# Three fp32r products for the RWKV projections, one activation table, variance on ScalarE, and a new order of TensorE's work

## Chip, cores, metric

One core of one Trainium2 chip. The metric is the device time of one execution in microseconds (us). The engines are TensorE (PE; its weight loads are listed as PEld), VectorE (DVE), ScalarE (ACT), GpSimd (POOL) and SyncE (SP, which issues most DMAs).

## What is computed

Two transformer layers on x of shape (8, 256, 256), each with a layer norm after attention and after the feed-forward part. Layer 0: an RWKV attention, then 8 experts of which each token takes 2. Layer 1: linear attention, then a ternary feed-forward part.

```
shifted = x moved by one token, first row 0
xk = x * mix_k + shifted * (1 - mix_k)          (same for v and r)
k, v, r = xk @ Wk.T, xv @ Wv.T, xr @ Wr.T
per token: out = (e1 * num + e2 * v) / (e1 * den + e2)
           num, den, max <- decayed by exp(w), the new token added
x = layernorm(x + (sigmoid(r) * out) @ Wo.T)
logits = x @ gate_w.T;  two largest, softmax over the two
x = layernorm(x + weighted sum of the two experts)
x = layernorm(x + linear attention(x));  x = layernorm(x + ternary ffn(x))
```

## The kernel before

The kernel is written engine by engine: each engine has its own program, which runs strictly in the order in which it is written, and the engines wait for one another through semaphores (`wait_ge`, `then_inc`). There is no scheduler. The work has three stages.

**Stage A** is the RWKV attention and the routing, one batch element ("block") of 256 tokens at a time, 8 blocks. It is written as slots: in slot `s` (`a_slot(s)`, lines 490, 861 and 1194) TensorE projects block s+1, VectorE and ScalarE run the recurrence of block s, block s-1 is normalised, and block s-2 is routed. All tiles of the recurrence lie in one SBUF tensor, `arena`, so the profile names most of them `arena`.

- TensorE, slot s: transposition of the normalised x1 of block s-2 (`turn_x1`), keys of block s+1 (`project`, kp_mm), logits of s-2, attention output of s-1, values of s+1, ranks of s-2, receptance (gate) of s+1. A projection (line 413) is 8 fp32 products of 128x128 by 256 columns; the token mixing is folded into two scaled copies of each weight in `wA`. A fp32 product stands in the trace as two matmul records.
- VectorE, slot s: `exponents(s)` (lines 1084 to 1093: maximum, scan, then the arguments eB, eA, eC of three exponentials), `finish_y(s-1)`, `states(s)` (bv, line 1104; scans den and num, lines 1107 and 1110), `choose(s-2)` (lines 1133 to 1158), `residual(s-1)` (line 1175, then bn_stats and bn_aggr, lines 1047 and 1051), `outputs(s)` (lines 1118 to 1126), `positions(s-2)` (lines 1164 to 1170).
- GpSimd, slot s: routing weights, the normalisation's scale and shift (`deviation`, lines 1566 to 1577) and the scatter of x1 rows into expert regions in DRAM (4 indirect DMAs a block). SyncE loads x of block s+2.

**Stage B** runs 39 tiles of 128 tokens through the experts (from about 117 us), **stage C** the second layer (from about 240 us). Neither is changed, but both start when what stands before them has ended.

## Time and profile before

| | |
|---|---|
| median of 3 runs | 407.81 us (407.49 to 408.16) |
| profiled execution | 410.51 us, its span 408.6 us |
| first fp32 projection begins | 4.79 us |
| VectorE begins `exponents` of block 0, block 7 | 9.97 us, 105.20 us |
| first product of stage B's tiles | 117.01 us |
| granted TensorE clock, mean over the span | 0.973 |

Times are of one execution. "Busy" is the time in which at least one instruction of the engine runs; instructions overlap by up to 0.09 us on VectorE and 0.14 us on ScalarE, so what an instruction costs its engine in a row is the distance from its start to the next start, a little under its duration. A group of n instructions is written xn. In the shapes, 510 is 2x255 columns. A word in brackets gives the wait before a row and what ended it.

### The profile page before, as it was taken

The page shows a single profiled execution, that of the slowest core. Times are in us where ns is not written, and L with a number is a line of the kernel's source. Part 1 is how long each engine was busy: PE and PEld are TensorE (multiplying, and loading weights), DVE is VectorE, ACT ScalarE, POOL GpSimd, SP SyncE. Part 2 cuts the span into 40 slices and gives each one's busy share as a digit, 9 for nine tenths or more (in the row PEclk, how much of TensorE's full clock was granted, in tenths as well). Part 3 has the DMA queues.
Part 4 walks back from the last instruction along what each step waited for, and adds up shares of the span by engine and source line. Part 5 has one row for each costly group of instructions (what it writes and reads, how often), then busy time and mean ns, then how long its engine had stood idle before and what let it go on. Part 6 is the DMA issues. An engine that isn't in the chain of part 4 may idle for free.

```text
span 408.6 us, 7333 instructions
## 1 busy us (share of the span) xinstructions
PE 373.9 (92%) x2234; PEld 325.4 (80%) x2234; DVE 293.4 (72%) x774; ACT 208.7 (51%) x435; POOL 129.6 (32%) x226
## 2 busy tenths in 40 slices
PE   8999999999858999999999858999999999999781
PEld 8888888888747776777777656898999899999680
DVE  4978999999975455797453265686969687886642
ACT  5474577557745333455335322556555645645451
POOL 2002355544645500002301077435344340401111
PEclk9999999999979999999999987999999999999987
DMA  7842864301133456533431132102020200000000
GB/s 219 279 173 86 121 219 136 104 33 53 52 90 118 134 178 199 163 107 100 131 116 52 53 91 65 53 1 77 2 79 2 77 29 2 26 2 26 2 26 26
DMA packets 28565, 35.75 MB, mean 87 GB/s; under 512 B 3696, under 2 KB 25712, under 8 KB 28272
## 3 DMA queue, kind: packets, MB, share of 16 engines
q1 hardware_dynamic: 19696, 21.78, 18.0%
q0 software_dynamic: 3072, 8.39, 6.3%
q10 hardware_dynamic: 5760, 5.12, 3.6%
q8 instruction: 19, 0.31, 0.4%
q14 instruction: 18, 0.15, 0.1%
HBM read 22.83 MB, written 12.45 MB: 86 GB/s over the span
## 4 chain that ended last, share of the span: by engine, by line
PE 47%; DVE 28%; ACT 8%; issue 7%; POOL 7%; DMA 1%; SPq 0%; ACTq 0%; POOLq 0%; DVEq 0%
PE bank L400 18%; PE bank L547 10%; PE bank L568 8%; DVE st L1047 4%; POOL arena L1638 3%; POOL nm L1575 2%; PE bank L527 2%; PE bank L557 2%; PE bank L736 2%; DVE arena L1107 2%; PE bank L410 2%; DVE arena L1110 2%; POOL rs L1572 2%; DVE arena L1481 2%; ACT arena L798 1%
## 5 line engine op out<-in xcount | busy, mean ns | idle before, releaser
L400 PE MATMUL bank<-arena 128*128 128x256 f32 (+2 forms) x576 | 116.6, 357 | 1.7 <-issue 0.7
L400 PEld LDWEIGHTS bank<-arena 128*128 128x128 f32 x576 | 99.8, 190 | 14.8 <-DVE arena L1463 2.0
L798 ACT ACTIVATE arena<-bank 128x256 f32<-128x256 f32 (+1 forms) x118 | 45.5, 422 | 45.7 <-PE bank L568 30.1
L547 PE MATMUL bank<-gu,arena 128*128 x156 | 53.9, 469 | 0.0
L1570 POOL TENSOR_TENSOR ve<-mv,eps 128x2 f32<-128x2 f32 x32 | 6.8, 213 | 145.4 <-DVE mv L1051 143.6
L803 ACT ACTIVATE arena<-arena,nm,rs 128x256 f32<-128x256 f32 x48 | 26.2, 596 | 38.5 <-POOL nm L1575 38.4
L568 PE MATMUL bank<-dn,arena 96*128 x156 | 41.1, 386 | 4.6 <-DVE arena L1261 3.8
L1638 POOL DMA_INDIRECT arena<-yg,ypos x32 | 31.3, 977 | 38.9 <-DMA yg<-arena 30.5
L1261 DVE COPY arena<-bank 96x256 f32<-96x256 f32 x39 | 16.3, 419 | 36.1 <-PE bank L557 32.6
L568 PEld LDWEIGHTS bank<-dn,arena 96*128 96x128 f32 x156 | 28.6, 190 | 14.8 <-issue 6.9
L1610 POOL DMA_INDIRECT xg<-x,pos x32 | 34.3, 1073 | 14.6 <-issue 7.3
L547 PEld LDWEIGHTS bank<-gu,arena 128*128 128x128 f32 x156 | 27.1, 194 | 8.5 <-issue 0.5
L964 ACT ACTIVATE arena<-bank 128x512 f32<-128x512 f32 (+2 forms) x32 | 15.6, 488 | 25.0 <-PE bank L400 21.4
L887 ACT ACTIVATE arena<-bank 128x176 f32<-128x176 f32 x39 | 12.3, 315 | 30.8 <-PE bank L547 30.0
L400 PE MATMUL bank<-x_hi,w1q 128*128 128x256 f32 x96 | 26.5, 307 | 1.5 <-ACT x_hi L798 1.5
L1445 DVE SCALAR_TENSOR_TENSOR arena<-arena,bank 128x512 f32<-128x512 f32 (+2 forms) x32 | 17.8, 556 | 12.5 <-ACT arena L964 12.0
L681 PE MATMUL bank<-w3q,fh 128*128 128x256 f32 x96 | 24.2, 305 | 1.4 <-DVE fh L1453 0.8
L1575 POOL TENSOR_SCALAR nm<-mv,rs 128x1 f32<-128x1 f32 x64 | 24.5, 395 | 3.2
L1572 POOL TENSOR_TENSOR rs<-ve,neghalf 128x2 f32<-128x2 f32 x32 | 23.9, 748 | 2.5
L400 PE MATMUL bank<-x_lo,w1q 128*128 128x256 f32 x96 | 24.5, 287 | 0.0
L803 ACT ACTIVATE x<-x,nm,rs 128x256 f32<-128x256 f32 x16 | 8.7, 592 | 28.1 <-POOL nm L1575 28.1
L400 PE MATMUL bank<-x_lo,w2q 128*128 128x256 f32 x80 | 20.7, 288 | 0.0
(211 smaller groups left out, 864.1 us busy)
## 6 DMA issues: line engine op xcount, KB each, us to landing
arena<-xg SPq DMA_DIRECT2D x39, 128.0 KB, 2.0
yg<-arena ACTq DMA_DIRECT2D x39, 128.0 KB
arena<-in_xT SPq DMA_DIRECT2D x8, 256.0 KB
x<-in_x SPq DMA_DIRECT2D x8, 256.0 KB, 4.7
out<-arena SPq DMA_DIRECT2D x8, 256.0 KB
gu<-in_w_gate SPq DMA_DIRECT2D x1, 1408.0 KB, 7.8
gu<-in_w_up SPq DMA_DIRECT2D x1, 1408.0 KB, 7.2
dn<-in_w_down SPq DMA_DIRECT2D x11, 128.0 KB, 5.2
```

What stands on the lines that cost most here:

```text
L400: last = pe.matmul(dst, l, r, start=i == 0, stop=i == len(pairs) - 1)
L547: last = pe.matmul(bank[BANK_GU[i % 2]][:, 0:2 * F], xtT[:, i % 2, chunk(k)], w[:, :, k, :, bass.ds(e, 1), :], start=k == 0, stop=k == KC - 1)
L568: last = pe.matmul(bank[BANK_Y][:, 0:C], hT[0:HALF, i % 2, q, :], dn[0:HALF, q, bass.ds(e, 1), :], start=q == 0, stop=q == 1)
L681: last = pe.matmul(halves(7)[:, t, :], l[:, p % 2, i, chunk(t)], w3q[:, f, :], start=f == 0 and t == 0 and q == 0, stop=f == NF - 2 and q ...
L798: return act.activation(dst, src, ACT.Copy)
L803: last = act.activation(dst[:, t, :], src[:, t, :], ACT.Identity, bias=nm[:, i, t:t + 1], scale=rs[:, i, t:t + 1])
L1047: last = dve.bn_stats(st[:, i, t, :], dst[:, t, :])
L1445: dve.scalar_tensor_tensor(f, f, 1.0, times, ALU.add, ALU.mult).then_inc(fx_ok, 1)
L1572: pool.tensor_tensor(rs[:, i, :], ve[:, i, :], neghalf[:, :], ALU.pow).then_inc(dev_step, 1)
L1575: last = pool.tensor_scalar(nm[:, i, t:t + 1], mv[:, i, t, 0:1], rs[:, i, t:t + 1], -1.0, ALU.mult, ALU.mult)
L1610: pool.indirect_dma_start(out=xg, out_offset=bass.IndirectOffsetOnAxis(ap=pos[:, n, j:j + 1], axis=0), in_=x1[:, n, :], in_offset=None).th ...
L1638: pool.indirect_dma_start(out=yy[b % 2][:, t, j, :], out_offset=None, in_=source, in_offset=bass.IndirectOffsetOnAxis(ap=ypos[:, n, j:j + ...
```

## The change

All of it is in stage A and its tail.

- **Projections** (`project`): each fp32 product becomes three fp32r products, high x high, high x low, low x high. Weights and x are split into a high part (ScalarE: `weights_high`, `xs_high`) and a low part (VectorE: `weights_low`, `xs_low`), for the weights once, for x once per block. The split weights lie in tensors that are used later (kv, fh, fl, w1q, w3q).
`xs_high(s+2)` is placed behind `keys(s+1)`. The normalisation of block s-2 moves to the head of the slot. `spread` computes mean and variance of x1 (two small copies, two Square with `accum_out`).
- **VectorE**: bn_stats and bn_aggr go for blocks 0 to 5; the residual addition becomes two instructions with `accum_out`; the two halves of each scan become one; `xs_low(s+2)` is placed between `finish_y` and `states`; the casts `sel` and `pos`, and `gap`, leave its slot (`pos` goes to GpSimd). The reciprocal is released by the last instruction of `outputs` instead of its second.
- **Start**: weights are scaled and split in pieces by both engines; the 2048-column memset of `dn` moves behind the splits, still ahead of block 0's `exponents`.
- **TensorE's slot**: keys, transposition, values, logits, output, ranks, gate.

```diff
 def project(b, j, dst, done):
     if j == 0:
-        pe.wait_ge(in_xsb[b % 2], 16 * (b // 2 + 1))
+        pe.wait_ge(xsl_ok, b + 1)
...
-            (wA[:, j, lag * KC + k, chunk(d)], s[:, k, 1 - lag:1 - lag + T])
-            for k in range(KC) for lag in range(2)])
+            pair for k in range(KC) for lag in range(2)
+            for pair in split([w[j][:, lag * KC + k, chunk(d)] for w in (wA_hi, wA_lo)],
+                              [s[b % 2][:, k, 1 - lag:1 - lag + T] for s in (xs_hi, xs_lo)])])
...
 # TensorE, a_slot
+    project(new, 0, halves(0), kp_mm)
     turn_x1(old)
-    project(new, 0, halves(0), kp_mm)
+    project(new, 1, halves(1 + new % 2), vp_mm)
     logits(old)
     output(now)
-    project(new, 1, halves(1 + new % 2), vp_mm)
     rank(old)
     project(new, 2, halves(3), rp_mm)
...
 # ScalarE
+def xs_high(b):
+    act.wait_ge(in_xsb[b % 2], 16 * (b // 2 + 1))
+    past(act, rp_mm, b - 1)
+    copy(xs_hi[b % 2][:, :, 1:], xs[b % 2][:, :, 1:]).then_inc(xsh_ok, 1)
...
+def gate_exponentials(s):
     act.wait_ge(carg_ok, s + 1)
     act.activation(eC[:, :, :], eC[:, :, :], ACT.Exp).then_inc(cexp_ok, 1)
     act.wait_ge(rp_mm, s + 1)
-    past(act, z_ok, s)
-    act.activation(gate[:, :, :], halves(3), ACT.Tanh, scale=0.5).then_inc(gate_ok, 1)
+    past(act, d_ok, s)
+    stepped(act.activation(gate[:, :, :], halves(3), ACT.Relu, bias=floor[:, :]))
+    act.activation(gate[:, :, :], gate[:, :, :], ACT.Exp, bias=floor[:, :], scale=-1.0).then_inc(gate_ok, 1)
...
+def spread(b):
+    act.wait_ge(r_ok[0], b + 1)
+    act.activation(mv[:, 0, :, 0], total[:, :], ACT.Copy, scale=1.0 / C)
+    stepped(act.activation(less[:, :], total[:, :], ACT.Copy, scale=-1.0 / (C * ROOT)))
+    for t in range(NT):
+        last = act.activation(squares[:, t, :], x1[:, NT * b + t, :], ACT.Square, bias=less[:, t:t + 1],
+                              scale=1.0 / ROOT, accum_out=mv[:, 0, t, 1:2])
+    last.then_inc(mv_ok[0], 1)
...
 # ScalarE, a_slot
+    normalise_x1(old)
+    exponents_high(s)
     copy_x1T(old)
-    exponentials(s)
+    gate_exponentials(s)
     keys(new)
-    gaps(old)
-    normalise_x1(now)
-    act.preload_act_table_set("natural_log_exp_and_others")
+    xs_high(s + 2)
+    odds(old)
+    spread(now)
     reciprocal(s)
...
 # VectorE
+def xs_low(b):
+    dve.wait_ge(xsh_ok, b + 1)
+    dve.tensor_tensor(xs_lo[b % 2][:, :, 1:], xs[b % 2][:, :, 1:], xs_hi[b % 2][:, :, 1:].bitcast(F32),
+                      ALU.subtract).then_inc(xsl_ok, 1)
...
     exponents(s)
     finish_y(now)
+    if s + 2 < B:
+        xs_low(s + 2)
     states(s)
```

What ScalarE executes in one slot, first before (from the copy of x1T, `bank5`, to the exponential that ends the reciprocal; `bank3` holds the gate, `bank0` the keys):

```order
L798 ACTIVATE arena<-bank5 128x512
L835 ACTIVATE arena<-arena 128x2x255
L840 ACTIVATE arena<-arena,wdec 128x255 x2
L843 ACTIVATE arena<-arena 128x512
L846 ACT_TABLE_LOAD
L846 ACTIVATE arena<-bank3 128x512
L798 ACTIVATE arena<-bank0 128x2x256
L824 ACTIVATE arena<-bank0,vec 128x256 x2
```

and in the changed kernel, from the first exponential of the slot (L866) on:

```order
L866 ACTIVATE arena<-arena 128x2x255
L871 ACTIVATE arena<-arena,wdec 128x255 x2
L807 ACTIVATE arena<-bank5 128x512
L876 ACTIVATE arena<-arena 128x512
L879 ACTIVATE arena<-bank3,floor 128x512
L880 ACTIVATE arena<-arena,floor 128x512
L807 ACTIVATE arena<-bank0 128x2x256
L855 ACTIVATE arena<-bank0,vec 128x256 x2
L807 ACTIVATE x3_hi<-arena 128x2x256
```

The table load is gone, the gate is two instructions, and a ninth row, the copy of x into its high part (`xs_high`, here into `x3_hi`), stands at the end of the run.

On VectorE, at the same place of the slot, before (from the argument of eC to the first scans):

```order
L1093 TENSOR_TENSOR arena<-arena 128x512
L1098 TENSOR_TENSOR arena<-arena 128x512
L1104 TENSOR_TENSOR arena<-arena,bank 128x2x255
L1107 SCALAR_TENSOR_TENSOR arena<-arena 128x255 x2
L1110 SCALAR_TENSOR_TENSOR arena<-arena 128x255 x2
```

and in the changed kernel:

```order
L1174 TENSOR_TENSOR arena<-arena 128x512
L1179 TENSOR_TENSOR arena<-arena 128x512
L1141 TENSOR_TENSOR x_lo<-arena,x_hi 128x2x256
L1185 TENSOR_TENSOR arena<-arena,bank 128x2x255
L1188 SCALAR_TENSOR_TENSOR arena<-arena 128x511
L1191 SCALAR_TENSOR_TENSOR arena<-arena 128x511
```

L1141 is `xs_low`, which waits for the ninth row of ScalarE above; the two scans and everything else of the slot stand behind it. (The names drop the number of the buffer here: `x_hi` is `x3_hi`.)

## Rows read from the trace of the kernel before

**Rows 1.** The page, part 1: busy time, share of the span, instructions
```profile
PE 373.9 (92%) x2234; PEld 325.4 (80%) x2234; DVE 293.4 (72%) x774; ACT 208.7 (51%) x435; POOL 129.6 (32%) x226
```

**Rows 2.** Windows: one period, 13.71 us; busy time by engine, granted clock
```profile
core 0: us, PE busy (x) PEld busy (x) DVE busy (x) ACT busy (x) POOL busy (x), PEclk, DMA share, GB/s
...
63.59:77.30 13.71, 13.71 (x73) 12.18 (x72) 13.26 (x38) 9.14 (x17) 6.86 (x10) 1.00 0.46 146
```

**Rows 3.** Timeline of ScalarE: start, duration, instruction, [wait before it <- what ended it]
```profile
77.03 1.09 ACT L803 ACTIVATE x<-x,nm,rs 128x256 f32<-128x256 f32 x2 [4.48 <-POOL nm L1575]
```

**Rows 4.** Timeline of VectorE, one period: start, duration, instruction
```profile
65.63 0.69 DVE L1091 TENSOR_TENSOR arena<-arena 128x510 f32<-128x510 f32 x1
...
68.06 0.68 DVE L1104 TENSOR_TENSOR arena<-arena,bank 128x510 f32<-128x510 f32 x1
68.85 1.27 DVE L1107 TENSOR_TENSOR_SCAN arena<-arena 128x255 f32<-128x255 f32 x2
...
72.61 0.69 DVE L1175 TENSOR_TENSOR x<-bank,x 128x512 f32<-128x512 f32 x1
73.33 0.75 DVE L1047 BATCH_NORM_STATS2 st<-x 128x6 f32<-128x256 f32 x2
...
74.28 0.65 DVE L1118 TENSOR_TENSOR arena<-arena,bank 128x512 f32<-128x512 f32 x1
...
77.00 0.19 DVE L1168 TENSOR_REDUCE pos_f<-hot_row 128x4 f32<-128x32 f32 x1
...
77.30 0.69 DVE L1084 TENSOR_TENSOR arena<-arena 128x512 f32<-128x512 f32 x1
```

**Rows 5.** Timeline of ScalarE, the same period
```profile
67.41 0.62 ACT L835 ACTIVATE arena<-arena 128x510 f32<-128x510 f32 x1
67.92 0.90 ACT L840 ACTIVATE arena<-arena,wdec 128x255 f32<-128x255 f32 x2
68.72 0.62 ACT L843 ACTIVATE arena<-arena 128x512 f32<-128x512 f32 x1
69.36 1.28 ACT L846 ACT_TABLE_LOAD   x1
70.65 0.60 ACT L846 ACTIVATE arena<-bank 128x512 f32<-128x512 f32 x1
...
71.62 0.84 ACT L824 ACTIVATE arena<-bank,vec 128x256 f32<-128x256 f32 x2
```

**Rows 6.** Timeline of TensorE: eight fp32 products, then two fp32r products of stage C
```profile
61.88 3.70 PE L400 MATMUL bank<-arena 128*128 128x256 f32 x16
...
300.81 0.28 PE L400 MATMUL bank<-x_lo,w1q 128*128 128x256 f32 x1
300.93 0.28 PE L400 MATMUL bank<-x_hi,w1q 128*128 128x256 f32 x1
```

**Rows 7.** Timeline of all engines, the start; last line: VectorE, block 7
```profile
1.51 1.76 DVE L1062 MEMSET dn<- 16x2048 f32 x1 [0.39 <-issue]
...
3.62 0.91 ACT L813 ACTIVATE arena<-raw_kvr,vec 128x256 f32<-128x256 f32 x2 [0.71 <-DMA raw_kvr<-in_Wk]
...
4.79 17.51 PE L400 MATMUL bank<-arena 128*128 128x256 f32 x80
...
9.97 0.69 DVE L1084 TENSOR_TENSOR arena<-arena 128x512 f32<-128x512 f32 x1 [1.93 <-ACT arena L824]
...
20.56 0.69 DVE L1084 TENSOR_TENSOR arena<-arena 128x512 f32<-128x512 f32 x1
...
105.20 0.68 DVE L1084 TENSOR_TENSOR arena<-arena 128x512 f32<-128x512 f32 x1
```

**Rows 8.** TensorE's two waits, the window behind them, and fp32 products in a later one
```profile
114.73 0.40 PE L468 MATMUL bank<-seen,ones 128*128 128x16 f32 x2 [1.92 <-DVE seen L1156]
...
116.70:120.10 3.40, 2.52 (x7) 1.69 (x8) 3.30 (x8) 2.36 (x6) 2.53 (x5) 0.50 0.42 117
...
245.15 1.91 PE L400 MATMUL bank<-wo,arena 128*128 128x256 f32 x4
```

## Prediction before the run

> **What bounds the kernel now.** I read the page first, then the windows of one period of stage A, then the timelines of single engines, with the waits that their rows name; the change is all in stage A. TensorE is busy for 92% of the span, VectorE for 72% [rows 1]. In one period of stage A, 13.71 us long, TensorE is busy all the time and VectorE 13.26 us, ScalarE only 9.14 [rows 2]. VectorE's slots start that far apart, and in its timeline no row of such a slot names a wait [rows 4]. So **two engines are full**, and VectorE sets the beat by its own work. ScalarE has time over: its normalisation waits 4.48 us for GpSimd [rows 3]. Two things are to be seen in this. Work taken from TensorE alone brings nothing. And VectorE never waits for ScalarE, though ScalarE pays for table loads, since the exponentials come before VectorE has to have them: eB ends at 68.03, bv starts at 68.06 [rows 4, 5].
>
> **TensorE, part by part.** A projection is now 16 matmul records in 3.70 us [rows 6], of which some 0.25 is the tail of the last record, so 0.43 us for each of 8 fp32 products. A fp32r product of the same 256 columns starts 0.12 us after the one before it [rows 6], and three times eight of them make 2.88. Three projections save 3 x 0.57 = 1.7 us in a slot, which leaves TensorE about 12.1 us of work. This is no gain by itself.
>
> **VectorE's own work in a slot**, from 13.71. The statistics go: 0.95 (from 73.33 to 74.28). The cast of the positions and the wait ahead of it: 0.2 of the 0.30 between 77.00 and 77.30. The two casts and the gap in `choose` lie in waits for the results before them: nothing. The residual in two pieces of 256 instead of one of 512 costs what it cost, 0.72 (72.61 to 73.33) [rows 4]. One scan for two saves an instruction's overhead in three places, some 0.06 each, and in `outputs` an instruction that waited for its predecessor no longer does, 0.12: 0.3 in all. `xs_low` is a new subtraction of 512 columns: 0.61, as the others (four such instructions, lines 1091 to 1098, fill the 2.43 us from 65.63 to 68.06) [rows 4]. Sum: 13.71 - 0.95 - 0.2 - 0.3 + 0.6 = 12.8 to 12.9.
>
> The accumulated outputs have no row here. From below they cost nothing, from above each a whole small instruction, 0.19 (the reduction at 77.00): 0 to 0.4 for two on VectorE, the same on ScalarE; I take 0.1, as the data are read anyway. The Trainium skill (VectorE: DVE Perf Modes, section "Two Vector instructions with no wait between them") says that an operation with an accumulator output is two instructions, the operation and the read of the accumulator. That speaks for the upper end; no run here shows it yet.
>
> **The wait that the change adds.** `xs_low(s+2)` on VectorE waits for `xs_high(s+2)` on ScalarE, which stands last in ScalarE's run from eB over the gate and the keys. Behind `xs_low`, in VectorE's order, stand bv, both scans, and with them the choice, the residual, the outputs and the next slot's arguments; TensorE's next keys wait for them too. ScalarE can begin eB only when VectorE has written its argument, 0.69 + 0.04 after the start at 65.63. Its run, start to start [rows 5]: eB 0.51 (67.41 to 67.92), eA 0.80 (to 68.72), copy of x1T from PSUM 0.48 (as the copy of the keys: two such starts between 70.65 and 71.62), eC 0.54 (0.62 less the overlap), Relu 0.60 and 0.04 to its end, since the Exp waits for it, Exp 0.54, kS 0.48, kU 0.71, and `xs_high` to its end 0.63. Sum 5.3. So `xs_low` starts 0.73 + 5.3 + 0.04 = 6.1 us after the start of eB's argument. VectorE has only eA's and eC's arguments and `finish_y` to do meanwhile, and is free after 2.43 us (65.63 to 68.06) [rows 4]. **It stands for 3.7 us in every slot with an `xs_low`**, s = 0 to 5.
>
> The slot is then 12.8 + 3.7 = **16.5 us**, against 13.7. Could something be later still at ScalarE's head, where the normalisation now stands before eB? From the residual's end, `spread` takes 1.6 (two small copies, an estimate of 0.2 each from the 0.19 of the reduction at 77.00, and two Squares like the normalisation's pair, 1.09 [rows 3]), GpSimd 2.7 as now (from 74.28, about where the aggregates end, to 77.03 [rows 3, 4]), the normalisation 1.1: 5.4. VectorE needs from the residual's end to the end of eB's argument 2.4 for the outputs, 0.4 for the positions, 2.0 and 0.7 for the maximum, scan and argument: 5.5. They arrive together, so nothing is added.
>
> **The table loads.** Two loads of 1.28 us go from ScalarE's slot [rows 5]. In the new ring above ScalarE's part is work, not loads, so they give nothing more than is in it. By the rows a load costs 1.29 us from its start (69.36) to the next instruction (70.65). The Trainium skill (ScalarE: Activation LUTs, "What ACT_TABLE_LOAD costs") puts a switch at about 2.66 us with a drain; the trace does not agree, and since the loads are off VectorE's path before, either figure leaves my sum as it is.
>
> **The start.** Now TensorE begins at 4.79 and VectorE `exponents` of block 0 at 9.97. In the changed kernel ScalarE loads its table only after the vector DMA: the first scaling at about 4.1 instead of 3.62. Four scalings of 0.41 to 0.46 (0.91 for two [rows 7]), VectorE's four low parts mostly behind them, 1.4, and `xs_low(0)`, 0.7: TensorE starts at 8.0. Keys at 8.0 + 2.9 + 0.2; kS and kU 1.2, `xs_high(1)` 0.6, `xs_low(1)` 0.7: 13.6. Then VectorE does the memset of `dn`, 1.76 [rows 7], and the two of `pick`, 0.35, before `exponents(0)`: 15.7. **+5.7 us.** If the cover of that memset were used (VectorE waits for the keys anyway), 2 us of it would not be there; but it stands behind `xs_low(1)`.
>
> **The sum.** Slot 0 was 10.59 long (9.97 to 20.56) [rows 7]; it gets 0.6 - 0.3 and a wait of 3.8 (no `finish_y` to cover, no x1T to copy): 14.7. Slot 1, without choice, by the same parts 14.2. Slots 2 to 5: 4 x 16.5 = 66.0. Slot 6 has no `xs_low`: 12.7. Together 107.6 from `exponents(0)` to `exponents(7)`, where it is 105.20 - 9.97 = 95.2 now: **+12.4**. In the last block the reciprocal starts two VectorE instructions later (0.6 and 0.7), and the gate's second instruction and the normalisation of block 5 stand ahead on ScalarE: **+2.2** for what stage B waits for. Stages B and C are unchanged and follow.
>
> **TensorE's clock.** Before, the clock fell to its lower level, 1.2 GHz (0.50 granted), after TensorE had waited 1.92 us before a pair of ranks and then again for the first tile: the window from 116.70 has 0.50, with 2.52 us busy of 3.40 [rows 8]. At that level four fp32 records take 1.91 us, where sixteen take 3.70 at 2.4 GHz [rows 6, 8]: twice as long. In the changed slot TensorE has 12.1 us of work in 16.5, and its wait of about 4.4 us lies in one piece ahead of the ranks, more than twice the 1.92. So I expect the clock to fall in many slots. What follows is gate and keys, 5.8 us at the full level, then the transposition that ScalarE's copy waits for; the slack there is about 0.6 us. A stretch at the lower level that holds 1.7 us of full-speed work costs 1.7 - 0.6 = 1.1 a slot; in four slots **+4**. Bounds: 0, if the fall lies over the wait itself, and (3.4 - 0.6) x 4 = 11, with 2 for the first projection, 13.
>
> 5.7 + 12.4 + 2.2 + 4 = **+24 us**. The profiled execution took 410.5 us with a span of 408.6, 2.7 above the median of the runs; I put the difference on the median, 407.8: **432 us**. A measurement of this kernel can tell about 0.2%, 0.8 us, from no change.
>
> **Rivals.**
> 1. *The same ring, with the clock up*: TensorE's products at full rate still all lie in slack. 428 us. For it: no row shows how the clock takes one wait of four microseconds between stretches of continuous work. 0.33.
> 2. *The clock in the ring*: every slot slow for gate, keys and transposition, +13 instead of +4: 441. The Trainium skill (TensorE: Matmul & The Clock Gate, "HAM oscillation") tells of kernels where a wait repeated in every iteration brings the slow clock in every iteration; by that rule this rival is the right one, and the trace's one fall in stage A's end agrees as far as it goes. 0.14.
> 3. *Faster: VectorE does not stand at `xs_low`.* The place is that one wait; its price is 3.7 us six times, and it decides: if the wait is under 0.3 us, the slots 0 to 7 take 107.6 - 22.2 = 85.4 us, TensorE (12.1) and VectorE (12.8) set the beat, and the whole is 5.7 - 9.8 + 2.2 = -2: 406 us. It needs ScalarE's run to end 3.4 us sooner than I add it up from its rows. Against it: that run is a chain in one engine's order, and its head waits for VectorE. 0.05.
> 4. *No change*: the wait is half as long and the start overlaps better, 408. 0.03.
>
> **Chances.** Forecast, ring with some slow stretches, 0.45; the rivals as given. Slower 0.92; same 0.02; faster 0.06, which is rival 3 and a part of rival 4. The range takes in rival 1 with a start 2 us and slots 0.4 us shorter (423) and rival 2 (441).
>
> **What would show it.** Right: in VectorE's timeline a wait of 3 to 4 us before the subtraction of `xs_low` in six slots, named as released by ScalarE; a period of 16 to 17 us; `exponents(0)` at 15 to 18 us, `exponents(7)` near 125; no table load in stage A; a wait of over 3 us on TensorE before the ranks. Wrong: a period below 14 us, or VectorE without waits, or a period over 15 us whose waits end on GpSimd or on `spread`. The clock term is read from the granted clock of the slots: at 1.00 throughout, 428 was right.

## The result, and the profile of the changed kernel

The changed kernel takes **436.66 us** (median of 4 runs, 435.93 to 437.74), the kernel before 407.8. The ratio is 1.071, with a 95% interval from 1.0685 to 1.0734: slower, as forecast (432 us), by 4.7 us more than forecast and inside the range (423 to 441). The profiled execution took 436.85 us, its span is 435.0 us.

The first two lines below are the page's busy times and its list of the granted clock, for [rows 1]; TensorE's busy share fell from 92% to 87% and VectorE's from 72% to 67%, while their busy times are nearly what they were (TensorE 2.7 us more, VectorE 0.2 less). ScalarE has 3.3 us more and GpSimd 9.8, and both are busy for under half of the span. What grew on the two full engines is idle time.

```profile
PE 376.6 (87%) x2426; PEld 336.0 (77%) x2426; DVE 293.2 (67%) x747; ACT 212.0 (49%) x484; POOL 139.4 (32%) x240
...
PEclk8996989898897589999999999799999999999986
```

One period of stage A as a window (columns: the stretch and its length, busy time and instructions by engine, granted clock, DMA share, GB/s), for [rows 2]. A period was 13.71 us with VectorE busy for 13.26; it is 17.43 with VectorE busy for 12.51. So the change did relieve VectorE, and the period is longer by more than it was relieved:

```profile
65.39:82.82 17.43, 13.87 (x97) 13.31 (x96) 12.51 (x31) 9.70 (x24) 8.43 (x13) 0.89 0.13 45
```

The timeline of VectorE in it (start, duration, instruction, in brackets the wait ahead of it and what ended it), for [rows 4], where no row had a bracket. Everything up to `xs_low` is back to back, then VectorE stands for 4.65 us, then it is back to back again to the next slot:

```profile
65.39 0.68 DVE L1167 TENSOR_TENSOR arena<-arena 128x512 f32<-128x512 f32 x1
...
67.36 0.71 DVE L1172 TENSOR_TENSOR arena<-arena 128x510 f32<-128x510 f32 x1
...
69.19 0.68 DVE L1179 TENSOR_TENSOR arena<-arena 128x512 f32<-128x512 f32 x1
74.52 0.69 DVE L1141 TENSOR_TENSOR x_lo<-arena,x_hi 128x512 fp32r<-128x512 f32 x1 [4.65 <-ACT x_hi L807]
75.13 0.68 DVE L1185 TENSOR_TENSOR arena<-arena,bank 128x510 f32<-128x510 f32 x1
...
79.75 0.42 DVE L1262 SCALAR_TENSOR_TENSOR x<-bank,x 128x256 f32<-128x256 f32 x1
80.10 0.08 DVE L1262 DVE_READ_ACCUMULATOR x<-bank,x 128x1 f32 x1
...
82.82 0.68 DVE L1167 TENSOR_TENSOR arena<-arena 128x512 f32<-128x512 f32 x1
```

The timeline of ScalarE over that wait, for [rows 5]. The table loads are gone. There is one run from the normalisation to `xs_high`, with a single gap, and `x_hi` is its last instruction. The head of the run waited for GpSimd (`nm`), not for VectorE:

```profile
67.43 1.09 ACT L812 ACTIVATE x<-x,nm,rs 128x256 f32<-128x256 f32 x2 [0.95 <-POOL nm L1667]
68.43 0.62 ACT L866 ACTIVATE arena<-arena 128x510 f32<-128x510 f32 x1
68.95 0.89 ACT L871 ACTIVATE arena<-arena,wdec 128x255 f32<-128x255 f32 x2
70.30 0.60 ACT L807 ACTIVATE arena<-bank 128x512 f32<-128x512 f32 x1 [0.46 <-PE bank L423]
70.79 0.62 ACT L876 ACTIVATE arena<-arena 128x512 f32<-128x512 f32 x1
71.32 0.68 ACT L879 ACTIVATE arena<-bank,floor 128x512 f32<-128x512 f32 x1
72.03 0.73 ACT L880 ACTIVATE arena<-arena,floor 128x512 f32<-128x512 f32 x1
72.66 0.58 ACT L807 ACTIVATE arena<-bank 128x512 f32<-128x512 f32 x1
73.14 0.83 ACT L855 ACTIVATE arena<-bank,vec 128x256 f32<-128x256 f32 x2
73.85 0.64 ACT L807 ACTIVATE x_hi<-arena 128x512 fp32r<-128x512 f32 x1
```

The waits by pairs from 20 to 140 us (engine and line, what it waited for: us in total, times, longest). The two buffers of `xs_low` together stand for six waits and 26.1 us; TensorE stands before the ranks in four slots, for 2.4 us in slot 2 and about 3.5 in slots 3 to 5, because the ranks wait for VectorE's choice, which stands behind `xs_low`:

```profile
DVE xT_lo L1141 <- ACT xT_hi L807: 13.4, 3, 4.8
PE bank L479 <- DVE seen L1238: 13.0, 4, 3.6
DVE x_lo L1141 <- ACT x_hi L807: 12.7, 3, 4.7
```

The start, for [rows 7], from the timelines of ScalarE (first two rows), TensorE (one) and VectorE (four). The table is loaded only after the vectors; TensorE begins at 8.63 us, at the lower clock; VectorE's memset of `dn` stands behind `xs_low(1)`; `exponents(0)` begins at 18.43 us, where it began at 9.97:

```profile
3.06 1.28 ACT L818 ACT_TABLE_LOAD   x1 [3.06 <-DMA vec<-in_vecs]
...
4.46 0.49 ACT L825 ACTIVATE kv_hi<-raw_kvr,vec 128x256 fp32r<-128x256 f32 x1
...
8.63 0.58 PE L413 MATMUL bank<-xT_hi,kv_hi 128*128 128x256 f32 x1 [3.17 <-DVE xT_lo L1141]
...
6.30 0.48 DVE L1133 SCALAR_TENSOR_TENSOR kv_lo<-raw_kvr,vec,kv_hi 128x256 fp32r<-128x256 f32 x1 [1.54 <-ACT kv_hi L827]
...
15.21 0.69 DVE L1141 TENSOR_TENSOR x_lo<-arena,x_hi 128x512 fp32r<-128x512 f32 x1 [2.94 <-ACT x_hi L807]
16.26 1.76 DVE L1155 MEMSET dn<- 16x2048 f32 x1 [0.36 <-issue]
...
18.43 0.69 DVE L1167 TENSOR_TENSOR arena<-arena 128x512 f32<-128x512 f32 x1
```

**Where the 26.4 us of span went.** `exponents(0)` to `exponents(7)` took 95.23 us before and 113.67 now: +18.4. The six waits at `xs_low` add 26.1, 4.35 on average, and 7.7 us come back in the rest of the slots, most of it VectorE's own work, which went from 13.7 us a slot to 12.7. The start takes +8.5. From `exponents(7)` to the end it is -0.5. The last sum hides something: up to the last product of the last tile of stage B it is +1.7 (127.85 us after `exponents(7)` against 126.18), and the rest of the program is 2.2 us shorter (175.1 against 177.2). That rest took 174.0 to 176.2 us in the profiled executions of all eleven experiments, with the same stage C; the one of before is the long one, as its 410.5 us against a median of 407.8 also says. Up to the end of stage B the loss is 28.6 us, and the medians differ by 28.9.

### The profile page after: what moved, and what is told of

Same layout as the page of the kernel before. It is cut to its first block, busy times and chain, and to the rows that moved or that the text cites. A ratio compares the mean times of both kernels' runs of the same rounds, so it can differ in the third digit from the quotient of the medians.

```text
span 435.0 us, 7770 instructions
## 1 busy us (share of the span) xinstructions
PE 376.6 (87%) x2426; PEld 336.0 (77%) x2426; DVE 293.2 (67%) x747; ACT 212.0 (49%) x484; POOL 139.4 (32%) x240
## 4 chain that ended last, share of the span: by engine, by line
PE 50%; DVE 25%; ACT 12%; issue 7%; POOL 4%; DMA 1%; ACTq 0%; POOLq 0%; DVEq 0%
PE bank L413 22%; PE bank L556 9%; PE bank L577 8%; DVE st L1103 4%; PE bank L423 2%; PE bank L745 2%; PE bank L690 2%; PE bank L566 2%; PE bank L536 2%; DVE arena L1191 2%; DVE arena L1573 2%; POOL nm L1667 2%; ACT arena L807 2%; DVE arena L1566 1%; DVE arena L1475 1%
## 5 line engine op out<-in xcount | busy, mean ns | idle before, releaser
L1662 POOL TENSOR_TENSOR ve<-mv,eps 128x2 f32<-128x2 f32 x32 | 7.8, 242 | 160.7 <-DVE mv L1107 108.3
L413 PE MATMUL bank<-arena 128*128 128x256 f32 (+2 forms) x192 | 37.9, 344 | 5.9 <-DVE arena L1179 4.4
L413 PEld LDWEIGHTS bank<-arena 128*128 128x128 f32 x192 | 31.4, 215 | 10.2 <-DVE arena L1179 4.6
L413 PE MATMUL bank<-x_hi,w1q 128*128 128x256 f32 x128 | 37.2, 315 | 1.5 <-ACT x_hi L807 1.5
L413 PE MATMUL bank<-x_lo,w1q 128*128 128x256 f32 x128 | 34.9, 297 | 0.0
L413 PEld LDWEIGHTS bank<-x_hi,w1q 128*128 128x128 f32 x128 | 26.1, 204 | 1.8 <-ACT x_hi L807 1.7
L1664 POOL TENSOR_TENSOR rs<-ve,neghalf 128x2 f32<-128x2 f32 x32 | 25.8, 807 | 2.5
L1667 POOL TENSOR_SCALAR nm<-mv,rs 128x1 f32<-128x1 f32 x64 | 25.5, 413 | 3.2
L413 PEld LDWEIGHTS bank<-x_lo,w1q 128*128 128x128 f32 x128 | 26.3, 206 | 0.0
```

Of the source, the lines that this page charges most:

```text
L413: last = pe.matmul(dst, l, r, start=i == 0, stop=i == len(pairs) - 1)
L1664: pool.tensor_tensor(rs[:, i, :], ve[:, i, :], neghalf[:, :], ALU.pow).then_inc(dev_step, 1)
L1667: last = pool.tensor_scalar(nm[:, i, t:t + 1], mv[:, i, t, 0:1], rs[:, i, t:t + 1], -1.0, ALU.mult, ALU.mult)
```

## Experiments

Three explanations stood against each other. Theory R: VectorE stands at `xs_low` because ScalarE's run ends with `xs_high`, and everything else follows from it. Theory C: the slow clock costs it. Theory S: it is ScalarE's and GpSimd's added work. The second question was what the start costs, the third whether a version beats both kernels. "Steady slots" are those between `exponents(3)` and `exponents(6)`.

**1. late_low: only the place of `xs_low`.**

```diff
-                if s + 2 < B:
-                    xs_low(s + 2)
                 states(s)
                 if 0 <= old:
                     choose(old)
+                if s + 2 < B:
+                    xs_low(s + 2)
```

> The changed kernel with one thing moved: VectorE subtracts xs_low(s+2) behind states and choose of the slot instead of ahead of bv and the scans. The same work, the same table, the same order on ScalarE and TensorE. Theory R (the ring: VectorE stands 4.35 to 4.73 us at xs_low behind ScalarE's xs_high, six times): the wait at xs_low is under 0.3 us in every slot, the slots from exponents(2) on are 12.7 to 13.0 us apart instead of 17.4, the six waits less what TensorE's own 12 us and the start put in their place are worth 22 to 26 us, the whole takes 411 to 415 us, and the clock stays up in the slots since TensorE no longer waits over 3 us before the ranks. Theory C (the slow clock is the cause and the wait a symptom, since TensorE's late transposition makes ScalarE late): the wait goes to the next place where VectorE needs TensorE or ScalarE, the slots stay above 16 us and the time above 430. Theory S (ScalarE's added work, the accumulating Squares, the two scalings and the normalisation behind GpSimd, sets the slot): ScalarE is busy for only 9.7 of 17.4 us but in a chain; the slots stay at 16 us or more with waits that end on the normalisation; above 428.

Measured 413.07 us; ratio to before 1.0154 (1.0116 to 1.0192). Steady slots of 13.03 to 13.05 us, the six waits gone. VectorE and its new period, from the timeline and the windows:

```profile
66.23 0.17 DVE L1240 TENSOR_TENSOR seen<-seen,hots 128x8 f32<-128x8 f32 x1
66.31 0.71 DVE L1141 TENSOR_TENSOR x_lo<-arena,x_hi 128x512 fp32r<-128x512 f32 x1
...
70.35:83.40 13.05, 12.41 (x99) 12.00 (x98) 12.50 (x31) 9.46 (x24) 8.91 (x13) 1.00 0.12 42
```

23.6 of the 28.9 us that the change had lost come back by one move, with no instruction added or left out. Theories C and S expected over 428. The clock is at its upper level in the steady slots without anything done about it, so the slow clock in these slots was a consequence of the wait. TensorE is busy for 12.4 us of the slot; I had forecast 12.1 for its work.

**2. mid_low: halfway.** The same two lines stand behind `states(s)`, ahead of `choose`.

> The changed kernel with VectorE's xs_low(s+2) behind states (bv and two scans, 3.5 us from the start of bv) but ahead of choose: a place halfway to that of late_low. It tells whether the wait is worth its full length or whether the cover counts. Theory R: VectorE's wait of 4.7 us shrinks by the 3.0 to 3.5 us of states, to 1.2 to 1.8 us in a steady slot, the slots are 14.2 to 14.9 us apart and the whole takes 416 to 421 us. If the loss of the changed kernel came from the mere presence of the pair, or from TensorE, the place would not matter: above 430.

Measured 417.48 us (ratio 1.0239, 1.0207 to 1.0272), slots of 14.02 to 14.03, the wait 1.2 us. The cover works by its length: the work moved in front is 2.84 us (75.13 to 77.97 in the changed kernel's trace, not the 3.5 that I had written), and 0.6 us comes from the clock, which stays up with so short a wait (below); together the 3.4 us by which the slot is shorter than 17.43.

```profile
DVE x_lo L1141 <- ACT x_hi L807: 2.4, 2, 1.2
DVE xT_lo L1141 <- ACT xT_hi L807: 1.2, 1, 1.2
```

**3. copies_alone: the pair in the kernel before.**

```diff
 # ScalarE
                 keys(new)
+                if 0 <= s and s + 2 < B:
+                    spare_high(s + 2)
 # VectorE
                     finish_y(now)
+                if s + 2 < B:
+                    spare_low(s + 2)
                 states(s)
```

> The kernel before, in all its parts, with only the two copies of the next xs added: ScalarE copies xs(s+2) to a spare fp32r buffer behind keys(s+1), VectorE subtracts that copy from xs behind finish_y and ahead of states, as xs_high and xs_low stand in the changed kernel. Nothing reads the results. TensorE's products, the tables, the statistics, the scans and the start are those of before. Theory R (the place of the pair in the two orders is the cause): in the rows of before ScalarE's keys end about 72.3, the copy ends about 73.0, and VectorE would be free at 68.1: a wait of 4.0 to 5.0 us at the subtraction, and 0.6 for the subtraction, six times: +27 to +34, the whole 434 to 442 us. A rival that lays the loss on the change's other parts (fp32r products, table, variance, TensorE's order, clock) expects only the added work: 0.6 x 6 = 3.7 us on VectorE, 411 to 412 us.

Measured 437.51 us (ratio 1.0738, 1.071 to 1.0766), with TensorE, the tables and the start as before (SyncE's loads of x also wait until the subtraction has read the buffer). That it is just as slow as the changed kernel is chance: its steady slots are longer, 19.06 us, and they begin 8.0 us earlier. 13.7, 0.6 for the subtraction and 4.9 for the wait make 19.2. Its timelines of VectorE (first two rows) and ScalarE:

```profile
87.72 0.68 DVE L1108 TENSOR_TENSOR arena<-arena 128x512 f32<-128x512 f32 x1
93.28 0.69 DVE L1112 TENSOR_TENSOR xT_lo<-arena,xT_hi 128x512 fp32r<-128x512 f32 x1 [4.88 <-ACT xT_hi L801]
...
89.62 1.28 ACT L854 ACT_TABLE_LOAD   x1
...
92.60 0.65 ACT L801 ACTIVATE xT_hi<-arena 128x512 fp32r<-128x512 f32 x1
```

This closes the case for theory R from the other side: taking the pair out of its place brings the time back, putting it into that place in the old kernel makes the loss. The table load, free before, now stands inside the run that VectorE waits for.

**4. no_split: the projections as one fp32 product again,** without `xs_high`, `xs_low` and the low parts of the weights.

```diff
-                        pair for k in range(KC) for lag in range(2)
-                        for pair in split([w[j][:, lag * KC + k, chunk(d)] for w in (wA_hi, wA_lo)],
-                                          [s[b % 2][:, k, 1 - lag:1 - lag + T] for s in (xs_hi, xs_lo)])])
+                        (wA_hi[j][:, lag * KC + k, chunk(d)].bitcast(F32), xs[b % 2][:, k, 1 - lag:1 - lag + T])
+                        for k in range(KC) for lag in range(2)])
...
```

> The changed kernel with the projections again as one fp32 product, of the table rounded to fp32r and the unsplit xs: no xs_high on ScalarE, no xs_low and no low parts of the table on VectorE; the one table on ScalarE, the variance there, TensorE's new order and everything else stay. The low parts of the table are left out of the result. Theory R: no wait behind ScalarE in VectorE's slot; VectorE has 12.1 us of its own work, TensorE 13.7 again (48 records of 0.23 and the rest), so TensorE sets the beat: slots of 13.6 to 14.2 us, and the start is shorter by the low parts: exponents(0) at 14 to 16; the whole takes 410 to 416 us. Theory S or an effect of the new order on TensorE: the slots stay above 16 us and the time above 428 with no split at all.

Measured 413.79 us (ratio 1.0138, 1.012 to 1.0155), steady slots of 13.87 us with TensorE busy for all of it. So one table, the variance on ScalarE and TensorE's new order together cost at most 0.16 us in a steady slot (13.87 against 13.71): the loss in these slots belongs to the split. I had the start wrong: `exponents(0)` began at 11.28 us, not at 14 to 16. And slot 1 took 17.2 us, against 14.6 before: VectorE waited 6.75 us for the attention output of block 0, which stands behind the values in TensorE's new order. With fp32 products the new order does cost there.

```profile
66.82:80.69 13.87, 13.87 (x74) 12.31 (x73) 11.98 (x31) 9.09 (x23) 8.62 (x13) 1.00 0.45 144
```

**5. fill: TensorE kept at work before the ranks.**

```diff
                     output(now)
+                if 0 <= now and 0 <= new < B:
+                    for i in range(16):
+                        pe.matmul(bank[7][:, 256:384], ones[:, :], ones[:, :], start=True, stop=True)
```

> The changed kernel with 16 products of the table of ones with itself (128 columns, into an unread part of a bank) on TensorE ahead of the ranks of every slot that has a next block; they stand in TensorE's wait of 3.6 to 4.0 us there and are read by nothing. They keep the engine at work where it waited. Expected: the granted clock is at its upper level in all slots from exponents(2) to exponents(7). Theory R: the slots stay 16.7 to 17.5 us apart, since VectorE stands at xs_low as long as before (4.3 us or more), and the whole takes 431 to 437 us; what the clock is worth is at most the copy of x1T's wait for TensorE, 0.5 us a slot, with a slow projection at the end. Theory C (the clock in the ring, rival 2 of the prediction): 3 us a slot come back, the slots are 14 to 15 us apart and the time is under 425.

Measured 433.52 us (ratio 1.0643, 1.0626 to 1.066): 3.1 us better, with the clock at 1.00 in these slots, which took 16.84 to 16.86 instead of 17.43 to 17.50 us. The wait at `xs_low` is 4.07 where it was 4.65. That is the price of the clock in the ring, 0.6 us a slot, in three slots (slot 2 took 17.59 us in both); by the traces `exponents(6)` begins 1.7 us earlier, and the rest of the gain lies behind it. Rival 2's 3 us in every slot is ruled out.

```profile
65.46:82.32 16.86, 16.21 (x130) 15.61 (x129) 12.52 (x32) 9.60 (x24) 8.43 (x13) 1.00 0.14 48
```

**6. old_order: TensorE's slot as before.** `turn_x1` stands ahead of the keys, and the values behind the output.

> The changed kernel with TensorE's slot in the order of before: transposition, keys, logits, output, values, ranks, gate. It tells whether the new order of TensorE costs or saves. Theory R: ScalarE's order is keys behind the copy of x1T in both; with the transposition first the keys end later by what the transposition waits for the normalisation, which delays kU and xs_high by 1 us or so, the values come later but VectorE stands at xs_low anyway: 434 to 443 us, with a wait at xs_low of 4 to 6 us. A rival that lays the loss on the new order (TensorE's long wait before the ranks and its slow clock) expects the wait to be shared out over the slot, the clock to stay up and a time under 430.

Measured 438.15 us (ratio 1.0744, 1.0713 to 1.0775), against 436.66 (1.0685 to 1.0734): the old order is no way out. Whether the new one is worth the 1.5 us is not settled, since the intervals overlap. The slots 4 and 5 are shorter in the old order, 16.93 us with the clock at 1.00, and the slots 2, 3 and 6 longer, 20.2, 18.4 and 16.1.

**7. early_memset.** The memsets of `dn` and `pick` stand ahead of `xs_low(1)`.

> The changed kernel, but VectorE clears dn (1.76 us) and the rows of pick ahead of xs_low(1) instead of behind it, so that this work stands in VectorE's wait for the keys of block 0. It shares out the start's 8.46 us. If the memsets are in the path of the start, exponents(0), 18.43 in the changed kernel, begins at 16.2 to 16.6, all later slots begin as much earlier, and the whole takes 434.4 to 435.2 us (1.5 to 2.2 less than 436.7). If the start's delay hangs on ScalarE's table load and TensorE's first projection alone, exponents(0) stays at 18.2 or later and the time within 0.5 us of 436.7.

Measured 435.38 us (ratio 1.0688, 1.0657 to 1.0719): `exponents(0)` at 16.79 instead of 18.43, `exponents(7)` at 130.95 instead of 132.10. So the memsets are in the path of the start. Of the 1.6 us gained there 1.15 are left at `exponents(7)`; the medians differ by 1.3, less than I had put as the least, but the single runs lie between 433.13 and 438.74, and they can't tell that from 1.6.

**8. start: the whole start mended, the slots left.**

```diff
-WARM = 9
+WARM = 14
-            act.wait_ge(in_vec, 16)
             act.preload_act_table_set("natural_log_exp_and_others")
+            act.wait_ge(in_vec, 16)
...
-                dve.wait_ge(whigh_ok, j + 1)
                 for k in range(KC):
+                    dve.wait_ge(whigh_ok, 4 * j + 2 * k + 1)
...
             weights_high(2)
+            xs_high(1)
```

> The changed kernel with its start alone mended, the slots left as they are: ScalarE loads its table before it waits for the vectors, VectorE subtracts each piece of a table's low part as soon as its high part is written (not after all four), xs_high(1) stands ahead of keys(0), the memsets of dn and pick (2.1 us) stand in slot 0's wait at xs_low, and TensorE has 14 instead of 9 warming products, so that it does not fall to the lower clock for its first projection. Expected by the rows of late_low's start (the same as the changed kernel's): table 1.3 less, first low part 1.5 less, projection of the keys 1.9 less at the full clock, memsets 2.1: exponents(0) at 11.8 to 12.8 instead of 18.43. If the start's delay is simply added to the end, the whole takes 430 to 432 us; what slot 0 and 1 give back (xs_low(2) stands behind TensorE's second block there) could leave it at 434.

Measured 431.16 us (ratio 1.0583, 1.0554 to 1.0611): `exponents(0)` at 11.90 us, 6.5 earlier, and 5.5 us less by the medians. In the trace slot 0 grew by 1.0 and slot 5 by 1.5, to 18.97. In slot 5 the lower clock lasted 3.1 us into the slot, over the beginning of the keys; in slot 4 it had ended after 0.2. The transposition came late, ScalarE's copy of x1T (first row) waited 2.00 us for it, and VectorE's wait at `xs_low` (second row) grew to 6.20:

```profile
101.19 0.60 ACT L811 ACTIVATE arena<-bank 128x512 f32<-128x512 f32 x1 [2.00 <-PE bank L423]
...
105.41 0.69 DVE L1146 TENSOR_TENSOR x_lo<-arena,x_hi 128x512 fp32r<-128x512 f32 x1 [6.20 <-ACT x_hi L811]
```

So the slow clock can cost far more than 0.6 us in a slot when it lasts until the keys.

**9. A version that beats both.** `best` is late_low and the mended start, with fillers at waits of TensorE, in slot 2 and at the start of stage B. `best2_nopool` also lets TensorE begin block 0 with the products of the high parts, as soon as these are there, and places the last fillers better:

```diff
+                if b == 0 and j == 0:
+                    pe.wait_ge(xsh_ok, 1)
+                    pe.wait_ge(whigh_ok, 4)
...
+                        for step, (w, x) in enumerate(((wA_hi, xs_hi), (wA_lo, xs_hi), (wA_hi, xs_lo))):
+                            if d == 0 and step == 1:
+                                pe.wait_ge(wlow_ok, 1)
+                            if d == 0 and step == 2:
+                                pe.wait_ge(xsl_ok, 1)
```

> late_low and the mended start together, with fillers (products of the table of ones that nothing reads) on TensorE at the two waits where late_low's clock fell: 13 ahead of the first transposition in slot 2, 10 and 8 in stage B's start. By the rows of late_low: start 5.5 to 6.5 us earlier, slot 2 with its projection of the values at full clock 1.5 to 2 us shorter, the tail 1 us shorter; 413.1 - 6 - 1.7 - 1 = 404.4, and 1 to 2 of it may not come through where another wait takes over: 403 to 407 us, under the 407.8 of before. Theory R is silent on the start; if the start's gain is eaten by slot 0 and 1 the time is 408 to 411.

> The version of the run best, with three small things: TensorE's keys of block 0 begin with the products of the high parts as soon as xs_high(0) is there (6.2 instead of 7.0 us) and take the low parts in behind, with 11 warming products; the fillers ahead of the first tile's transposition go; 5 fillers stand ahead of the logits of block 5, where the clock fell and output(6) took 3.54 instead of 1.9 us. Expected: 0.7 us from the start, 0 to 1.6 from the tail: 405 to 406.5 us against 407.1.

Measured: `best` 407.13 us (ratio 0.9986, 0.9971 to 1.0), which can't be told from before; `best2_nopool` **405.6 us (ratio 0.9941, 0.9915 to 0.9968)**, 0.6% faster than before and 7% faster than the changed kernel. So the parts of the change allow a small gain, once the pair of copies stands where VectorE doesn't wait for it and the start is mended.

**10. best2: the subtraction on GpSimd.** `xs_low` moves from VectorE's program to GpSimd's, between `weights` and `deviation`.

> The same as the run before, and the subtraction xs_low(s+2), s = 0 to 5, on GpSimd, behind its weights and ahead of the deviation, where it stood idle for 1.4 us (74.2 to 75.6 in best); a subtraction of 512 columns takes GpSimd 1.28 us (kv_lo in the changed kernel). VectorE's slot loses 0.6 of 12.5 us, and TensorE's 12.4 us of the slots of 13.04 come next: slots of 12.4 to 12.8 us, five of them, 1.2 to 3 us: 402.5 to 405 us. If GpSimd's deviation (rs, nm) is put off by it, or the two engines slow each other, the slots stay at 13.0 or grow, and the time is 406 or more.

Measured 405.71 us (ratio 0.9939, 0.9912 to 0.9966), no better than without it; the slots are 13.34, 13.28 and 12.98 us long where they were 13.04. It was neither TensorE nor a late deviation. The timelines of VectorE (first three rows) and GpSimd (last) show that the two engines hold each other up: an addition of two SBUF operands on VectorE, 0.69 us long in `best2_nopool`, takes 1.66 beside the subtraction on GpSimd, and the next one starts 1.59 us after it instead of 0.60. In the next slot it is the other addition, with 1.59. VectorE is given 0.6 us in a slot and loses 0.9 to 1.0.

```profile
73.27 1.66 DVE L1225 TENSOR_TENSOR arena<-arena 128x512 f32<-128x512 f32 x1
74.86 0.68 DVE L1227 TENSOR_TENSOR arena<-arena 128x512 f32<-128x512 f32 x1
...
86.93 1.59 DVE L1227 TENSOR_TENSOR arena<-arena 128x512 f32<-128x512 f32 x1
...
73.09 1.30 POOL L1744 TENSOR_TENSOR xT_lo<-arena,xT_hi 128x512 fp32r<-128x512 f32 x1
```

The Trainium skill names this contention (GPSIMD Engine Reference, section "1. Specifications"): GpSimd shares its SBUF interface with VectorE, and VectorE instructions with two SBUF inputs contend. The trace agrees. My expectation had named it as the way in which the move could fail.

## Why the prediction was right, and where its sizes were off

**The bound and the ring.** Right. That VectorE sets the beat, that it would stand at `xs_low` for ScalarE's `xs_high` in six slots, and that this is the change's main cost: experiments 1 to 3 show it. Its own work came out at 12.7 us a slot (17.43 less the wait) against 12.8. The ring's kind was right, but the figures that I had named as signs of it were all a little low: a wait of 4.65 us in a steady slot (3 to 4), a period of 17.4 (16 to 17), `exponents(0)` at 18.4 (15 to 18), `exponents(7)` at 132.1 (near 125).

**The wait, 3.7 us: the term that was mis-sized.** It is 4.73 in a steady slot, counted as I had counted, from when VectorE could have started the next instruction (69.19 and 0.60) to 74.52. I placed `xs_low` 6.1 us after the start of eB's argument; it is 7.16 (67.36 to 74.52). The missing 1.06 us is made of four parts. The normalisation, which waits for GpSimd, ends 0.3 later than eB's argument (I had called it a tie, "nothing is added"), so it is the way over ScalarE's Squares, GpSimd and the normalisation that closes the ring; theory S is right for this 0.3 us. The copy of x1T waits 0.46 us for TensorE's transposition, and starts 0.55 later than my sum has it; this is the clock, as the first projection was still running late, and in experiment 5, with the clock up, this copy starts without a wait, 0.80 us after eA. Relu and Exp, which take their bias from a tile, step by 0.71 and 0.63 where I used 0.64 and 0.54 from instructions without one. The rest is rounding.

**The clock, +4.** The mechanism was right, and its price in the ring about half of mine: 0.6 us a slot in three slots (experiment 5), where I had 1.1 in four. As forecast the clock fell after TensorE's long wait before the ranks. The timeline of TensorE shows the wait, then products 0.12 us apart, then 0.21 to 0.22 apart (1.2 GHz instead of 2.4); the windows show the granted clock of such a stretch and of the next:

```profile
79.31 0.40 PE L479 MATMUL bank<-seen,ones 128*128 128x16 f32 x2 [3.56 <-DVE seen L1238]
...
80.10 0.28 PE L413 MATMUL bank<-xT_hi,w3q 128*128 128x256 f32 x1
80.22 0.35 PE L413 MATMUL bank<-xT_hi,w1q 128*128 128x256 f32 x1
...
80.59 0.42 PE L413 MATMUL bank<-xT_hi,w3q 128*128 128x256 f32 x1
80.81 0.42 PE L413 MATMUL bank<-xT_hi,w1q 128*128 128x256 f32 x1
...
80.28:83.69 3.41, 3.41 (x18) 3.41 (x18) 3.34 (x8) 2.36 (x8) 1.79 (x4) 0.50 0.00 0
83.69:87.10 3.41, 3.41 (x30) 3.41 (x30) 3.38 (x5) 2.46 (x6) 2.61 (x3) 1.00 0.00 0
```

Such a stretch came in each of the four slots with that wait, so the rule of the Trainium skill (TensorE: Matmul & The Clock Gate, section "HAM oscillation"), that a wait in each iteration brings the slow clock in each iteration, agrees with the trace. What failed was the price that rival 2 joined to it: the slow stretch lay mostly over the gate, which had slack, and cost 0.6 us a slot, not 3. Slot 5 of experiment 8 shows that this isn't safe.

**The slots: 16.4 with the clock forecast, 18.4 measured.** Slots 2 to 5 took 70.0 us together, just the 66.0 and 4 of the forecast, and this is luck: without the slow clock the steady slot is 16.85 us (experiment 5) and not 16.5, and the clock costs 0.6 and not 1.1. Slots 0 and 1 took 15.0 and 14.4 (14.7 and 14.2). The term that was missing is in slot 6: 14.34 us, where I had put VectorE's own 12.7. Without `xs_low` VectorE comes to TensorE's results before TensorE has them, and waits 1.30 us for the logits and 0.32 for the attention output. The first of these waits in VectorE's timeline of the changed kernel:

```profile
126.39 0.24 DVE L1214 MAX8 mx<-bank 128x8 f32<-128x8 f32 x2 [1.30 <-PE bank L413]
```

In experiment 5, with the clock up in the gate of the slot before, it is 0.27.

**The start, +5.7: too small by 2.8.** It is 8.46. The vectors landed and the table was loaded 0.4 later than I had it; VectorE's four low parts step by 0.40 each behind all four high parts, so TensorE began at 8.63, not 8.0; and its first projection ran at the lower clock after a wait of 3.17 us, 1.6 us longer than the 2.9 I took. I had the clock of the first projection only in the upper bound of the clock's term, with 2 us, and not in the forecast. Experiment 8 takes 6.5 of the 8.46 us away with the same work in another order and five more warming products, so most of it is order and clock, not work.

**Behind the last block, +2.2.** By the trace +1.8 at the first tile's transposition (13.57 us after `exponents(7)` against 11.81) and +1.7 at the last tile. The number is near, but by luck: I had laid it to the reciprocal and to ScalarE, and it came another way. Stage B's first load needs two things, VectorE's table of tiles and the rows of x1 that GpSimd scatters. The table was ready 8.25 us after `exponents(7)` before and 8.13 in the changed kernel. The last scatter of block 5 started 3.86 us after it before, and now starts 8.02 after it. Its way is longer now: it waits for ScalarE's Squares, GpSimd's scale and shift, and the cast of the positions on GpSimd. How the 4.2 us are shared out among them is not shown. So SyncE issues the first load 11.46 us after `exponents(7)` instead of 9.29. GpSimd and SyncE before (first two rows) and in the changed kernel:

```profile
109.06 1.50 POOL L1610 DMA_INDIRECT xg<-x,pos  x1 [0.30 <-issue]
114.49 3.73 SPq L365 DMA_DIRECT2D arena<-xg  x4
...
140.12 0.96 POOL L1711 DMA_INDIRECT xg<-x,pos  x1 [0.30 <-issue]
143.56 3.73 SPq L379 DMA_DIRECT2D arena<-xg  x4
```

In experiment 5, where only fillers are added on TensorE, the last scatter starts 4.50 us after `exponents(7)`, the reciprocal and the gate stand where they stand in the changed kernel, and the first tile's transposition begins 11.78 us after it, as early as before. (VectorE begins `exponents(7)` there 0.74 us late, since it waits for the ranks behind the fillers; with that added, both are still earlier than in the changed kernel.)

**The sum.** +24 against 28.9 of the medians, and against 28.6 in the traces up to the end of stage B. What is missing is 2.8 us at the start and 2.0 in the slots, less the 0.5 that I had too much behind them. The spans differ by only 26.4, because the profiled execution of before was 2.7 above its median and that of the changed kernel 0.2.

**The accumulated outputs.** That an accumulator is read by an instruction of its own, as the Trainium skill has it (VectorE: DVE Perf Modes, section "Two Vector instructions with no wait between them"), is in the trace as DVE_READ_ACCUMULATOR, of 0.08 us; but the two halves of the residual with their reads take 0.70 us from 79.40 to 80.10, where the one instruction took 0.72 [rows 4]. It costs nothing here, below my 0.1.

## What to carry to other kernels

When a change splits an operand on one engine and finishes it on a second, look where the first half stands in the first engine's order: if it is behind a run that the second engine itself releases, the second engine waits for the whole run. Add up that run from the rows of the kernel before, and put the waiting half behind as much independent work as the run is long; here one move of two lines was worth 24 us, and halfway was worth 19. The other way out, an earlier place for the first half in ScalarE's order, was not tried. Relief on both full engines (0.8 us of busy time a slot on VectorE, 1.3 on TensorE) shows only after that. And where a forecast adds up one engine's chain, look at which of the waits ends last there: in slot 6 and behind the last block it was TensorE's and GpSimd's.

## What was not expected of the hardware

- A 512-column addition of two SBUF operands on VectorE took 1.59 to 1.66 us instead of 0.69 beside a 512-column subtraction on GpSimd, so work moved from one to the other brought no time.
- ScalarE's accumulated Squares: the read is shown as 0.18 us long, but the next Square starts only 0.09 us after it does, so it overlaps with it by half.
- A clock that falls after a wait hurts most where nothing has slack: the same fall cost 1.6 us in the first projection, 0.6 us in a steady slot, and 1.5 us more in the one slot where it lasted into the keys.
